# GpSimd's bias rows and bias table ahead of tile 5's low part of x

## The chip, the core and the metric

The kernel runs on one core of one Trainium2 chip. The metric is device time in microseconds; the time before is the median of three runs. An engine runs its instructions in order and starts one when the semaphores that it waits for have arrived, so the order written in a queue decides who stands behind whom.

## What is computed

```python
# x: (128, 32, 512), cond_128: (128, 128); cut to what matters
h = gelu(gelu(cond @ W0 + b0) @ W1 + b1)
att = softmax(h @ W2 + b2)                       # (128, 8)
agg_w = einsum('bk,koi->boi', att, weight)       # a 32 x 32 mixing matrix for each batch row
agg_b = att @ bias_k
y = einsum('boi,bih->boh', agg_w, x) + agg_b[:, :, None]
result = y @ W_base.T + b_base
ax = y @ A_w.T
probs = softmax(y @ router_w.T)                  # 8 experts
mixed = sum_e probs[e] * (ax @ cores[e])
out = x + result + 2 * mixed @ B_w.T
```

## The kernel before

Four batch rows of 32 channels fill 128 partitions: 32 tiles of 128 x 512, worked in 16 pairs (p is a pair, t a tile, h a half of the columns). The layer's order is turned round: first u = x W^T (512 outputs and 24 columns more, for A_w and the router), then the mixing matrix of the tile from the left. Every fp32 product is made from three products of fp32r halves, so each operand has a high part (_h) and a low part (_l): for x, for u, for the mixing matrices A, for z.

For a tile the work passes through the engines like this. SP loads x. VectorE transposes it (transpose_x), ScalarE rounds the high part (high_x), GpSimd subtracts for the low part (low_x; VectorE does tiles 0 to 2). TensorE makes product(t, 0) and product(t, 1); ScalarE and VectorE take them out as u_h and u_l (high_u, low_u). TensorE mixes (mix_first, mix_second) with A_h and A_l. Those come from GpSimd (mixing_terms makes the sum over 8 kernels, mixing_blocks spreads it to ablk), ScalarE (high_matrices rounds A_h) and GpSimd again (low_matrices). Then VectorE adds the bias table sbias to the small columns, ScalarE takes the exponentials, VectorE makes z (routed), TensorE transposes z (z_transposes), multiplies with the cores (core_pair, weights core_h and core_hl) and adds the tail, whose rows 96 to 98 are the bias rows that GpSimd copies from bias_rows to tail_s (bias_rows_of). VectorE adds x and SP stores.

All orders are written out by hand, one list for each engine. What matters here:

- GpSimd, start-up (lines 408 to 429): mixing matrices of pair 0, terms of pair 1, low_x(3), blocks of pair 1, low_x(4), low_matrices(1), low_x(5), the bias rows of pair 0, the bias table sbias for tiles 4 to 31. Then the loop from pair 2 on (line 430): mixing_matrices(p), low_x(2p + 2), low_matrices(p), low_x(2p + 3), bias_rows_of(p - 1). The table's first user is VectorE's small_columns(2) in the pass p = 3 (line 867); tiles 0 to 3 have a table of VectorE's own (line 974).
- ScalarE, loop from p = 2: high_u(2p, 0), high_mT, high_x(2p + 2), exps, high_u(2p, 1), exps, high_matrices(p), high_x(2p + 3), high_u(2p + 1, 0), high_u(2p + 1, 1), high_zT. high_matrices(2) waits for GpSimd's ablk, and high_u(5, 0) is behind it.
- VectorE: low_x, transposes, core_hl's low part (line 996), then the loop of low_u, low_mT, small_columns, transpose_x, final, routed.
- TensorE, loop from p = 2: product(2p, 0), core_pair(p - 2), the mixing, product(2p, 1), the tail of tile 2p - 4, product(2p + 1, 0), the tail of tile 2p - 3, product(2p + 1, 1), z_transposes(p - 1). product(t, 0) waits for u_l of (t - 1, 0) and for the low part of x of tile t: product(6, 0) so for low_u(5, 0) and low_x(6).
- SP brings the three bias rows (line 289) after VectorE's aggb_hl.

Of the kernel before, what the change touches and what calls it, by code (L numbers as in the profile page):

```python
# [16 lines left out]
def adaln_ffn(nc, x, cond, W0, b0, W1, b1, W2, b2, weight, bias_k, W_base, b_base, A_w, B_w,  # L17
# [41 lines left out]
    with ExitStack() as ctx:  # L59
# [6 lines left out]
        def sem(name):  # L66
            return ctx.enter_context(nc.semaphore(name))
# [131 lines left out]
        def u_ps_of(t, h):  # L199
# [35 lines left out]
        xT_ps, xT_ok, xT_h_ok, xT_ld_ok, xT_lp_ok = (  # L235
            sem("xT_ps"), sem("xT_ok"), sem("xT_h_ok"), sem("xT_ld_ok"), sem("xT_lp_ok"))
# [91 lines left out]
        def _(pool):  # L328
            def low_x(t):
                pool.wait_ge(xT_h_ok, t + 1)  # L330
                pool.tensor_tensor(xT_l[:, t % TBUFS], xT[:, t % 2], xT_h[:, t % TBUFS].bitcast(F32),  # L331
                                   ALU.subtract).then_inc(xT_lp_ok, 1)
# [24 lines left out]
            def mixing_matrices(p):  # L357
                mixing_terms(p)
                mixing_blocks(p)

            def low_matrices(p):

                pool.wait_ge(ah_ok, p + 1)
                pool.tensor_tensor(A_l[:, p % ABUFS].rearrange("p n t -> p (n t)"),  # L364
                                   ablk[:].rearrange("p n s o -> p (n s o)"),
                                   A_h[:, p % ABUFS].rearrange("p n t -> p (n t)").bitcast(F32),
                                   ALU.subtract).then_inc(al_ok, 1)

            def bias_rows_of(p):
                if p == 0:  # L370
                    pool.wait_ge(rows_back, 16 * 3)
                wait_past(pool, tail_ps, 2 * p - 2)
                pool.tensor_copy(tail_s[BIAS:BIAS + 3, p % 2].rearrange("p n t -> p (n t)"),
                                 bias_rows[BIAS:BIAS + 3, p * 2 * P:(p + 1) * 2 * P]).then_inc(brow_ok, 1)
# [28 lines left out]
            for n in range(2):  # L403
# [14 lines left out]
            pool.wait_ge(xT_lp_ok, 2)  # L418
            low_matrices(1)
            pool.wait_ge(al_ok, 2)  # L420
            low_x(5)
            pool.wait_ge(xT_lp_ok, 3)
            bias_rows_of(0)
            pool.wait_ge(brow_ok, 1)
            pool.wait_ge(wsum_s_ok, 1)
# [1 line left out]
            pool.tensor_tensor(sbias[:, S0:TILES], aggb_col[:, S0:TILES].unsqueeze(2).to_broadcast([P, TILES - S0, SM]),  # L427
                               wsum_s[:].unsqueeze(1).to_broadcast([P, TILES - S0, SM]), ALU.mult).then_inc(sbias_p_ok, 1)
            pool.wait_ge(sbias_p_ok, 1)
            for p in range(2, PAIRS):  # L430
                pool.wait_ge(brow_ok, p - 1)
                mixing_matrices(p)
                if p < PAIRS - 1:
                    pool.wait_ge(ablk_ok, p + 1)
                    low_x(2 * p + 2)
                    pool.wait_ge(xT_lp_ok, 2 * p)
                    low_matrices(p)
                    pool.wait_ge(al_ok, p + 1)
                    low_x(2 * p + 3)
                    pool.wait_ge(xT_lp_ok, 2 * p + 1)  # L440
                else:
                    low_matrices(p)
                    pool.wait_ge(al_ok, p + 1)
                bias_rows_of(p - 1)
# [614 lines left out]
```

## Time and profile before

| | us |
|---|---|
| median of three runs | 160.94 |
| the three runs | 158.39, 160.94, 161.4 |
| the profiled execution | 158.68 |
| its span in the profile | 156.9 |

| engine | busy us | share of the span |
|---|---|---|
| TensorE, matmuls | 148.3 | 95% |
| TensorE, weight loads | 144.7 | 92% |
| VectorE | 132.4 | 84% |
| GpSimd | 117.1 | 75% |
| ScalarE | 77.5 | 49% |

The span is the time from the first to the last instruction in the profiled execution; 1.8 us of its device time lie around it. A share is an average over stages that have different limits, so it says where to look and not what a change is worth: for that the chain that ended last and the waits in one stretch are read. The granted clock of TensorE stood at its full level in all 40 slices of the page.

### The profile page before, as it was taken

What the parts mean: (1) busy time and instruction counts of PE and PEld (TensorE: products, weight loads), DVE (VectorE), ACT (ScalarE), POOL (GpSimd) and SP (SyncE); (2) the same over time, 40 slices, a digit from 0 to 9 for tenths busy, and PEclk for the clock granted to TensorE, in tenths of its full rate; (3) what the DMA queues carried; (4) which work ended last, traced back from release to release, by engine and by line L of the source; (5) the groups of instructions that cost most, each with busy time, mean ns of one, the idle gap of its engine ahead of it and who ended that gap; (6) DMA issues with size and microseconds to landing.
All of it is one profiled execution on the core that took longest, in us unless ns stands there. A gap on an engine that the chain in (4) does not pass through costs nothing.

```text
span 156.9 us, 3627 instructions
## 1 busy us (share of the span) xinstructions
PE 148.3 (95%) x1160; PEld 144.7 (92%) x1160; DVE 132.4 (84%) x274; ACT 77.5 (49%) x236; POOL 117.1 (75%) x162
## 2 busy tenths in 40 slices
PE   6989899995999999999999999999999999998991
PEld 5779799895999999999999999999999999997990
DVE  3584978992999989999998999999999999967781
ACT  3585748634445545463627264545445454634421
POOL 7774596499999999879797978879787878795100
PEclk9999999999999999999999999999999999999999
DMA  4999914199989292929375665648342516030315
GB/s 72 274 275 193 200 23 142 40 309 214 257 272 257 85 281 109 255 101 261 124 231 178 203 198 195 205 168 240 107 165 77 191 65 205 13 131 0 134 45 222
DMA packets 27552, 26.34 MB, mean 168 GB/s; under 512 B 2756, under 2 KB 18884, under 8 KB 27534
## 3 DMA queue, kind: packets, MB, share of 16 engines
q1 hardware_dynamic: 26764, 25.87, 58.2%
q8 instruction: 9, 0.15, 0.4%
q0 software_dynamic: 192, 0.11, 0.4%
q10 hardware_dynamic: 578, 0.14, 0.4%
q14 instruction: 9, 0.07, 0.2%
HBM read 17.67 MB, written 8.39 MB: 166 GB/s over the span
## 4 chain that ended last, share of the span: by engine, by line
PE 82%; DVE 6%; POOL 4%; ACT 2%; issue 2%; DVEq 0%; POOLq 0%; ACTq 0%
PE banks L476 54%; PE banks L487 14%; PE banks L544 4%; PE banks L553 2%; PE pz L525 2%; DVE z L880 2%; DVE WT_l L836 1%; PE pz L533 1%; PE banks L558 1%; DVE u_l L836 1%; PE pz L534 1%; POOL sbias L427 1%; POOL xT_l L331 1%; ACT xT_h L693 1%; ACT u_h L699 1%
## 5 line engine op out<-in xcount | busy, mean ns | idle before, releaser
L476 PE MATMUL banks<-WT_h,xT_h 128*128 128x280 f32 (+1 forms) x256 | 75.1, 293 | 2.4 <-DVE u_l L836 2.0
L476 PE MATMUL banks<-WT_l,xT_h 128*128 128x280 f32 (+1 forms) x256 | 73.2, 286 | 0.0
L476 PE MATMUL banks<-WT_h,xT_l 128*128 128x280 f32 (+1 forms) x256 | 73.1, 285 | 0.0
L476 PEld LDWEIGHTS banks<-WT_h,xT_h 128*128 128x128 f32 x256 | 48.1, 188 | 3.4 <-DVE u_l L836 2.6
L699 ACT ACTIVATE u_h<-banks 128x280 fp32r<-128x280 f32 (+1 forms) x64 | 25.1, 393 | 49.0 <-PE banks L476 48.7
L476 PEld LDWEIGHTS banks<-WT_l,xT_h 128*128 128x128 f32 x256 | 48.2, 188 | 0.0
L476 PEld LDWEIGHTS banks<-WT_h,xT_l 128*128 128x128 f32 x256 | 48.1, 188 | 0.0
L331 POOL TENSOR_TENSOR xT_l<-xT,xT_h 128x512 fp32r<-128x512 f32 x29 | 37.7, 1299 | 4.7 <-ACT xT_h L693 2.6
L836 DVE TENSOR_TENSOR u_l<-banks,u_h 128x280 fp32r<-128x280 f32 (+1 forms) x64 | 27.5, 430 | 9.1 <-ACT u_h L699 8.5
L845 DVE STREAM_TRANSPOSE xT<-x_re 128x512 f32<-128x512 f32 x30 | 33.2, 1106 | 0.3 <-issue 0.3
L880 DVE SCALAR_TENSOR_TENSOR z<-small,rinv,eprob 128x128 f32<-128x128 f32 x32 | 25.5, 835 | 1.6
L364 POOL TENSOR_TENSOR A_l<-ablk,A_h 128x256 fp32r<-128x256 f32 x16 | 11.9, 742 | 11.3 <-ACT A_h L704 11.0
L337 POOL TENSOR_TENSOR term<-kwrep,attcol 128x512 f32<-128x512 f32 x16 | 16.8, 1050 | 4.0 <-ACT attcol L768 2.8
L693 ACT ACTIVATE xT_h<-xT 128x512 fp32r<-128x512 f32 x30 | 18.7, 625 | 1.4 <-DVE xT L845 1.3
L487 PE MATMUL banks<-u_h,A_h 128*128 128x280 f32 (+1 forms) x64 | 18.8, 293 | 0.0
L487 PE MATMUL banks<-u_h,A_l 128*128 128x280 f32 (+1 forms) x64 | 18.3, 286 | 0.0
L487 PE MATMUL banks<-u_l,A_h 128*128 128x280 f32 (+1 forms) x64 | 18.2, 285 | 0.0
L898 DVE TENSOR_TENSOR out_sb<-banks,x_sb 128x512 f32<-128x512 f32 x26 | 17.6, 677 | 0.0
L710 ACT ACTIVATE eprob<-small,nmax 128x8 f32<-128x8 f32 x32 | 9.4, 295 | 9.8 <-DVE nmax L872 9.8
L341 POOL TENSOR_TENSOR term<-term 128x256 f32<-128x256 f32 x16 | 12.0, 748 | 1.3
L544 PE MATMUL banks<-tail_w,tail_s 128*128 128x256 f32 x64 | 12.8, 284 | 0.0
L487 PEld LDWEIGHTS banks<-u_h,A_h 128*128 128x128 f32 x64 | 12.1, 189 | 0.1
(126 smaller groups left out, 200.9 us busy)
## 6 DMA issues: line engine op xcount, KB each, us to landing
x_sb<-in_x_dram SPq DMA_DIRECT2D x32, 256.0 KB, 3.3
out_dram<-out_sb SPq DMA_DIRECT2D x31, 256.0 KB, 2.0
x_re<-in_x_dram SPq DMA_DIRECT2D x60, 128.0 KB, 3.9
Wb_sb<-in_L_ffn_W_base_dram SPq DMA_DIRECT2D x4, 256.0 KB, 4.1
W_sb<-in_L_cond_W_dram SPq DMA_DIRECT2D x2, 64.0 KB, 2.4
out_dram<-out_sb ACTq DMA_DIRECT2D x1, 128.0 KB, 2.2
out_dram<-out_sb SPq DMA_DIRECT2D x1, 128.0 KB, 2.3
cond_sb<-in_cond_dram SPq DMA_DIRECT2D x1, 64.0 KB, 2.3
```

The costliest lines, as they stand in the source:

```text
L331: pool.tensor_tensor(xT_l[:, t % TBUFS], xT[:, t % 2], xT_h[:, t % TBUFS].bitcast(F32), ALU.subtract).then_inc(xT_lp_ok, 1)
L337: pool.tensor_tensor(term[:], kwrep[:].unsqueeze(1).to_broadcast([P, 2, KC, CH]), attcol[:, 2 * p:2 * p + 2, :].unsqueeze(3).to_broadcast( ...
L341: pool.tensor_tensor(flat[:, :, 0:4 * CH], flat[:, :, 0:4 * CH], flat[:, :, 4 * CH:8 * CH], ALU.add).then_inc(half_ok, 1)
L476: last = pe.matmul(u_ps_of(t, h), a[:, t % TBUFS, c, :], w[:, c, h, 0:COLS[h]], start=(c == 0 and n == 0), stop=(c == DC - 1 and n == 2))
L487: last = pe.matmul(banks[:, bank, 0:COLS[h]], left[:, a, n, :], right[:, t % UBUFS, h, 0:COLS[h]], start=(m == 0), stop=(m == 2))
L544: last = pe.matmul(banks[:, bank, 0:OH], tail_s[:, t // 2 % 2, t % 2, :], tail_w[:, h * OH:(h + 1) * OH], start=False, stop=True, skip_gro ...
L693: act.activation(xT_h[:, t % TBUFS], xT_ps_of(t) if t < EARLY else xT[:, t % 2], ACT.Copy).then_inc(xT_h_ok, 1)
L699: act.activation(u_h[:, t % UBUFS, h, 0:COLS[h]], u_ps_of(t, h), ACT.Copy).then_inc(u_h_ok, 1)
L836: return dve.tensor_tensor(out_, whole, high.bitcast(F32), ALU.subtract)
L845: dve.transpose(xT[:, t % 2].rearrange("p c (s i) -> p c s i", s=SPT), x_re[:, slot:slot + SPT].rearrange("p s (d c) -> p c s d", c=DC)).t ...
L880: dve.scalar_tensor_tensor(out=z[:, n], in0=small[:, n, 0:R].unsqueeze(1).to_broadcast([P, E, R]), scalar=rinv[:, n:n + 1], in1=eprob[:, n ...
L898: dve.tensor_tensor(out_sb[:, t % OBUFS, :].rearrange("p (h o) -> p h o", h=2), banks[:, t % 4:r1_bank(t) + 1:r1_bank(t) - t % 4, 0:OH], x ...
```

## The change

On GpSimd, in the start-up, low_x(5) and the wait for its end move from ahead of the bias rows of pair 0 to behind the bias table. Nothing else differs.

```diff
@@ -418,8 +418,6 @@
             pool.wait_ge(xT_lp_ok, 2)
             low_matrices(1)
             pool.wait_ge(al_ok, 2)
-            low_x(5)
-            pool.wait_ge(xT_lp_ok, 3)
             bias_rows_of(0)
             pool.wait_ge(brow_ok, 1)
             pool.wait_ge(wsum_s_ok, 1)
@@ -427,6 +425,8 @@
             pool.tensor_tensor(sbias[:, S0:TILES], aggb_col[:, S0:TILES].unsqueeze(2).to_broadcast([P, TILES - S0, SM]),
                                wsum_s[:].unsqueeze(1).to_broadcast([P, TILES - S0, SM]), ALU.mult).then_inc(sbias_p_ok, 1)
             pool.wait_ge(sbias_p_ok, 1)
+            low_x(5)
+            pool.wait_ge(xT_lp_ok, 3)
             for p in range(2, PAIRS):
                 pool.wait_ge(brow_ok, p - 1)
                 mixing_matrices(p)
```

## Rows read from the trace of the kernel before

**Rows 1.** The page: the chain that ended last, shares of the span by engine.

```profile
PE 82%; DVE 6%; POOL 4%; ACT 2%; issue 2%; DVEq 0%; POOLq 0%; ACTq 0%
```

**Rows 2.** Waits of TensorE, 28 to 140 us: total, times, longest us.

```profile
PE banks L476 <- DVE u_l L836: 2.0, 2, 1.6
```

**Rows 3.** Busy time by stretch: length, each engine's busy us (instructions), clock, DMA share, GB/s.

```profile
47.22:139.19 91.97, 91.97 (x750) 91.97 (x751) 86.45 (x166) 45.68 (x144) 77.72 (x102) 1.00 0.54 169
```

**Rows 4.** The chain that ended last, in order of time: start us, us, what.

```profile
29.17 0.64 ACT xT_h L693
...
33.19 1.06 POOL term L337
...
36.20 0.62 POOL ablk L353
...
37.78 0.30 ACT u_h L699
...
38.10 0.46 DVE u_l L836
```

**Rows 5.** Timeline of GpSimd: start us, us, instruction, idle before and its releaser.

```profile
27.25 0.73 POOL L364 TENSOR_TENSOR A_l<-ablk,A_h 128x256 fp32r<-128x256 f32 x1 [0.64 <-ACT A_h L704]
29.95 1.29 POOL L331 TENSOR_TENSOR xT_l<-xT,xT_h 128x512 fp32r<-128x512 f32 x1 [1.97 <-ACT xT_h L693]
31.30 0.40 POOL L373 CAST tail_s<-bias_rows 3x256 fp32r<-3x256 f32 x1
31.78 1.33 POOL L427 TENSOR_TENSOR sbias<-aggb_col,wsum_s 128x672 f32<-128x672 f32 x1
...
36.89 1.26 POOL L331 TENSOR_TENSOR xT_l<-xT,xT_h 128x512 fp32r<-128x512 f32 x1
...
44.47 1.29 POOL L331 TENSOR_TENSOR xT_l<-xT,xT_h 128x512 fp32r<-128x512 f32 x1
```

**Rows 6.** VectorE: all z's (ns shortest, median, longest), then its timeline.

```profile
L880 DVE SCALAR_TENSOR_TENSOR z<-small,rinv,eprob x32: 344/685/1444, 25.1 to 148.9; 128x128 f32<-128x128 f32 x32
...
20.27 0.59 DVE L974 TENSOR_TENSOR sbias<-aggb_col,wsum_s 128x96 f32<-128x96 f32 x1
...
29.70 0.15 DVE L836 TENSOR_TENSOR core_hl<-cores_sb,core_h 128x16 fp32r<-128x16 f32 x1
...
34.25 1.09 DVE L880 SCALAR_TENSOR_TENSOR z<-small,rinv,eprob 128x128 f32<-128x128 f32 x2
...
44.51 2.21 DVE L880 SCALAR_TENSOR_TENSOR z<-small,rinv,eprob 128x128 f32<-128x128 f32 x2
46.65 0.44 DVE L836 TENSOR_TENSOR u_l<-banks,u_h 128x280 fp32r<-128x280 f32 x1
```

**Rows 7.** Timeline of TensorE, matmuls (PE) and weight loads (PEld).

```profile
29.91 0.36 PE L533 MATMUL pz<-zT_h,core_hl 128*96 128x256 f32 x1
...
33.02 0.29 PE L476 MATMUL banks<-WT_h,xT_h 128*128 128x280 f32 x1
...
36.58 0.38 PE L525 MATMUL pz<-ident,z 128*128 128x128 f32 x2
38.61 0.40 PE L476 MATMUL banks<-WT_h,xT_h 128*128 128x280 f32 x1 [1.65 <-DVE u_l L836]
...
47.14 0.19 PEld L476 LDWEIGHTS banks<-WT_h,xT_h 128*128 128x128 f32 x1 [0.16 <-DVE u_l L836]
...
138.81 0.38 PE L525 MATMUL pz<-ident,z 128*128 128x128 f32 x2
...
138.95 0.37 PE L476 MATMUL banks<-WT_h,xT_h 128*128 128x280 f32 x1
```

**Rows 8.** Waits of GpSimd, 36 to 140 us: total, times, longest us.

```profile
POOL A_l L364 <- ACT A_h L704: 7.2, 9, 0.8
```

**Rows 9.** SP's issue of the bias rows, and their time from issue to landing.

```profile
21.77 1.88 SPq L289 DMA_DIRECT2D bias_rows<-aggb_hl  x3
...
DMA to landing us min/median/max: 2.2/2.2/2.2
```

## The prediction

> **What bounds the kernel now.** I read the chain that ended last first: 82% of the span is TensorE, so any time that can be won is a place where that chain leaves TensorE [rows 1]. Next the waits of TensorE from 28 us to 140 us: there are two, both for VectorE's low half of u, 2.0 us together, the longer 1.6 us [rows 2]. From 47.22 to 139.19 us TensorE is busy for all of its 91.97 us [rows 3]. So between the start-up and the last pairs there is one hole. It lies at 36.96 to 38.61 us, ahead of product(6, 0) [rows 7].
>
> The chain in order of time tells who digs it [rows 4]. Going back from 38.61: low_u(5, 0) on VectorE (38.10), high_u(5, 0) on ScalarE (37.78), then high_x(7), and ScalarE had been standing at high_matrices(2), which waits for GpSimd's ablk of pair 2 (36.20 + 0.62 = 36.82). high_u(5, 0) is merely queued behind that wait: its product was finished long before. GpSimd came to pair 2 late (33.19), since ahead of it stood low_x(5), the bias rows and the bias table; and low_x(5) itself waited for high_x(5), which ended at 29.17 + 0.64 = 29.81. GpSimd's own rows show it: it ends low_matrices(1) at 27.25 + 0.73 = 27.98, stands idle for 1.97 us, starts low_x(5) at 29.95, then copies the bias rows (31.30, 0.40) and makes the table (31.78, 1.33) [rows 5].
>
> **The change, step by step.** No instruction is added, removed or resized. Two go ahead of a third, on GpSimd alone.
>
> 1. What moves into the hole. The copy and the table take 0.40 + 1.33 = 1.73 us, and each instruction of GpSimd starts about 0.08 us after the one before (31.30 + 0.40 to 31.78), so 1.89 us with both gaps [rows 5]. The idle time ahead of low_x(5) is 1.97 us. They fit, with 0.08 us left. After: copy at about 28.05, table 28.53 to 29.86, low_x(5) at 29.94, against 29.95 before. So low_x(5) doesn't get later, and TensorE, which reads it from 33.02 on [rows 7], has 1.8 us to spare either way.
>
> 2. Are their inputs there? The table needs wsum_s and aggb_col, which VectorE's own table for tiles 0 to 3 had at 20.27 us [rows 6]. The copy needs the three rows that SP's queue brings: their issues fill 21.77 to 23.65 us and each lands 2.2 us after its issue [rows 9]. Even counted from the end of the last, 25.9 us, that is 2.1 us ahead of 28.05. Cost nothing. Nor is a DMA queue moved past: GpSimd issues none in this stretch, and SP waits for none of the three instructions.
>
> 3. What comes earlier. Pair 2's terms start at 31.24 + 0.08 = 31.32 us instead of 33.19: 1.87 us earlier. Their length was 36.82 - 33.19 = 3.63 us [rows 4], so ablk of pair 2 is ready at 34.95. ScalarE is idle there and repeats its steps: 1.79 us from ablk to TensorE (36.82 to 38.61). u's low half is then ready for TensorE at 36.74.
>
> 4. Where TensorE is by then. Its z transposes of pair 1 start at 36.58. Where nothing is late a product follows these by 0.14 us (138.81 to 138.95), so TensorE is free at 36.72 [rows 7]. The two meet: TensorE's stall of 38.61 - 36.72 = 1.89 us shrinks to 36.74 - 36.72 = 0.02 us. low_x(6), which product(6, 0) wants too, ended at 36.89 + 1.26 = 38.15 and now ends at 36.28 [rows 5]. This gives 1.87 us.
>
> 5. What the table now lies beside. At 29.70 VectorE makes core_hl's low part out of two SBUF tensors [rows 6], and GpSimd was idle then; now the table runs until 29.86. That such pairs cost something shows in the z's: the shortest of 32 took 0.34 us, the longest 1.44, and the two at 44.51 took 2.21 together just as GpSimd's low x ran (44.47, 1.29) [rows 5, 6]. The lower bound is nothing; the upper bound is a wait until the table ends, 29.86 - 29.70 = 0.16 us. TensorE wants core_hl at 29.91 and core_hl ended at 29.85 [rows 6, 7], so 0.1 us of it reaches TensorE. I take 0.07, near the upper end, since the z's look like one waiting for the whole of the other. The Trainium skill, SBUF — State Buffer, "Who interferes with whom", says just this: a VectorE instruction with two SBUF inputs and a GpSimd one that reads SBUF exclude each other for a whole instruction; by it the sum would have 0.1 here, and the trace of z agrees.
>
> 6. The z's of pair 1. They ran at 34.25, 1.09 us for two [rows 6]; after the change GpSimd does ablk and low_x(6) beside them, not terms. At best 1.09 us again, at worst 2.21. From 34.35 the worst ends at 36.56. The low half of u follows a z's end with no gap (44.51 + 2.21 = 46.72, next start 46.65, 0.44 long) and would be done at 36.93, TensorE going on at 36.98: 0.24 us worse. Taken as nothing, because a GpSimd instruction of 0.6 us and then one of 1.3 would have to catch both z's fully; the 0.24 stays in the range.
>
> 7. Further on. All engines shift by nearly the same amount, so the small stall at 47.14 (0.16 us, [rows 7]) may stay or vanish: 0 to 0.16 us of gain, taken as nothing. From there on TensorE has no hole and carries the shift to the end. x tiles are fetched well ahead; the waits of [rows 2] name no DMA.
>
> Sum: 1.87 - 0.07 = 1.8 us. The profiled execution took 158.68 us, so 156.9. The three runs shown have a median of 160.94 and reach from 158.39 to 161.4; the profiled one lies 2.26 us below the median, near the fastest. The same saving off the median gives 160.94 - 1.8 = 159.1 us, a ratio of 0.989. That is my number.
>
> **Rivals.**
>
> A. Part of it is given back by VectorE (step 6 at its worst, with step 5's 0.16): gain 1.87 - 0.16 - 0.24 = about 1.5 us, 159.4. For it: the z's at 44.51. Against: it needs two full hits.
>
> B. It does nothing: the bias rows' DMA is late and low_x(5) waits behind it. It pays nothing if the rows land at 29.9 (29.9 + 1.89 + 1.29 + 0.08 = 33.2, the old start of pair 2); by [rows 9] they land 4 us before. 160.9.
>
> C. Slower: the new phase between GpSimd and VectorE puts every later pair's z's at 2.21 us. At 44.51 that length cost TensorE 0.16 us of stall; in 12 more passes 1.92 us, which turns 1.8 us of gain into 0.1 of loss, 161.1. It decides where a pass costs over 0.15. Against: from 47.22 on TensorE had no stall [rows 3] although the median z of 32 took twice the shortest [rows 6], and GpSimd waits for ScalarE's A_h there (9 times, 7.2 us [rows 8]), so its phase is set by TensorE's pace and not by its lead, and only the first passes can change.
>
> **How the numbers follow.** Forecast (gain 1.6 to 2.0) 0.76; A 0.12; B 0.05; C 0.04; the rest 0.03 for something that no row shows. Two per cent, about what a measurement of this kernel can tell from no change, is 3.2 us; no case reaches it in either direction, and only the scatter of the runs, 3.0 us between lowest and highest, can carry it there: faster 0.10, same 0.86, slower 0.04. The range goes from the fast end, 158.39 - 2.0 = 156.4, to the median with B, 160.9.
>
> **What would show it.** In the changed kernel's trace: GpSimd with almost no idle time between low_matrices(1) and pair 2, the table ending near 29.9; low_x(5) still starting at about 29.95; pair 2's terms at 31.3; ScalarE's A_h of pair 2 near 35.0; TensorE's wait for u_l ahead of product(6, 0) under 0.3 us; a span near 155.1. It is wrong if GpSimd waits ahead of the bias copy, if low_x(5) comes later than 30.2, if TensorE still stands over 0.5 us near 37, or if a later stall of TensorE between 47 and 137 us appears that wasn't there.

## The result and the profile after

| | before | after |
|---|---|---|
| median, us | 159.73 (4 runs, 158.39 to 161.4) | 156.55 (4 runs, 156.38 to 156.6) |
| profiled execution, us | 158.68 | 156.59 |
| its span, us | 156.9 | 154.8 |

The changed kernel takes 0.988 of the time of before (95% interval 0.986 to 0.9899), 1.9 us less. Two of the four runs of before were disturbed ones, 2.5 to 3.0 us above its undisturbed 158.4 to 158.5, and the ratio leaves such runs out.

The chain that ended last, from the page of the changed kernel, shares of the span by engine:

```profile
PE 88%; DVE 4%; ACT 3%; issue 2%; DVEq 0%; POOL 0%; POOLq 0%; ACTq 0%
```

GpSimd had 4% of the chain in [rows 1] and has none now; TensorE went from 82 to 88%. The timeline of GpSimd, against [rows 5]:

```profile
27.10 0.73 POOL L364 TENSOR_TENSOR A_l<-ablk,A_h 128x256 fp32r<-128x256 f32 x1 [0.65 <-ACT A_h L704]
27.90 0.40 POOL L373 CAST tail_s<-bias_rows 3x256 fp32r<-3x256 f32 x1
28.38 1.33 POOL L425 TENSOR_TENSOR sbias<-aggb_col,wsum_s 128x672 f32<-128x672 f32 x1
29.81 1.30 POOL L331 TENSOR_TENSOR xT_l<-xT,xT_h 128x512 fp32r<-128x512 f32 x1
31.19 1.05 POOL L337 TENSOR_TENSOR term<-kwrep,attcol 128x512 f32<-128x512 f32 x1
...
34.08 0.61 POOL L353 TENSOR_TENSOR ablk<-term,bmask 128x256 f32<-128x256 f32 x1
34.77 1.29 POOL L331 TENSOR_TENSOR xT_l<-xT,xT_h 128x512 fp32r<-128x512 f32 x1
```

The 1.97 us of idle time are gone; no row from 27.90 to pair 2's low_x(6) at 34.77 carries an idle bracket. low_x(5) starts at 29.81, where it stood at 29.95, and pair 2's terms at 31.19 instead of 33.19. This execution was already 0.14 us ahead at 28 us (product(4, 0) at 28.05 against 28.19), which is scatter of the start-up; 1.86 us are the change.

ScalarE, VectorE and TensorE in the same stretch:

```profile
34.72 0.42 ACT L704 ACTIVATE A_h<-ablk 128x256 fp32r<-128x256 f32 x1 [1.56 <-POOL ablk L353]
35.05 0.62 ACT L693 ACTIVATE xT_h<-xT 128x512 fp32r<-128x512 f32 x1
35.57 0.38 ACT L699 ACTIVATE u_h<-banks 128x280 fp32r<-128x280 f32 x1
...
29.57 0.16 DVE L836 TENSOR_TENSOR core_hl<-cores_sb,core_h 128x16 fp32r<-128x16 f32 x1
...
34.12 2.09 DVE L880 SCALAR_TENSOR_TENSOR z<-small,rinv,eprob 128x128 f32<-128x128 f32 x2
36.13 0.43 DVE L836 TENSOR_TENSOR u_l<-banks,u_h 128x280 fp32r<-128x280 f32 x1
...
36.45 0.38 PE L525 MATMUL pz<-ident,z 128*128 128x128 f32 x2
36.62 0.39 PE L476 MATMUL banks<-WT_h,xT_h 128*128 128x280 f32 x1
...
44.85 0.38 PE L525 MATMUL pz<-ident,z 128*128 128x128 f32 x2
45.03 0.40 PE L476 MATMUL banks<-WT_h,xT_h 128*128 128x280 f32 x1
```

product(6, 0) starts 0.17 us after the z transposes, 0.03 us more than the 0.14 of a place without a wait; in [rows 7] it was 2.03 us. u_h(5, 0) is done at 35.95, but u_l(5, 0) starts at 36.13 only: what stands last there now is VectorE's pair of z's, not ScalarE. The waits of TensorE from 28 to 140 us, against the 2.0 us of [rows 2]:

```profile
PE banks L476 <- DVE u_l L836: 0.3, 1, 0.3
```

This one lies ahead of product(4, 0), at 28.05, and was there before. The 2.1 us of span add up like this: 0.14 us of scatter ahead of 28 us; 1.85 us at product(6, 0), which is 38.61 - 36.62 = 1.99 less that 0.14; and another 0.12 us at product(8, 0), at 47.14 before and 45.03 now. From there both kernels run alike.

### The profile page after: what moved, and what is told of

Its sections match the earlier page's. It is cut to its first block, busy times and chain, and to the rows that moved or that the text cites. A ratio compares the mean times of both kernels' runs of the same rounds, so it can differ in the third digit from the quotient of the medians.

```text
span 154.8 us, 3627 instructions
## 1 busy us (share of the span) xinstructions
PE 147.8 (96%) x1160; PEld 144.4 (93%) x1160; DVE 133.2 (86%) x274; ACT 77.5 (50%) x236; POOL 117.0 (76%) x162
## 4 chain that ended last, share of the span: by engine, by line
PE 88%; DVE 4%; ACT 3%; issue 2%; DVEq 0%; POOL 0%; POOLq 0%; ACTq 0%
PE banks L476 59%; PE banks L487 15%; PE banks L544 5%; PE pz L525 2%; PE banks L553 2%; DVE z L880 2%; PE pz L533 1%; PE pz L534 1%; DVE WT_l L836 1%; ACT L753 1%; DVE u_l L836 1%; ACT WT_h L726 1%; PE banks L558 1%; PE banks L518 1%; ACT u_h L699 1%
## 5 line engine op out<-in xcount | busy, mean ns | idle before, releaser
L845 DVE STREAM_TRANSPOSE xT<-x_re 128x512 f32<-128x512 f32 x30 | 33.2, 1106 | 0.3 <-issue 0.3
L880 DVE SCALAR_TENSOR_TENSOR z<-small,rinv,eprob 128x128 f32<-128x128 f32 x32 | 26.2, 859 | 1.6
```

What stands on the lines that cost most here:

```text
L845: dve.transpose(xT[:, t % 2].rearrange("p c (s i) -> p c s i", s=SPT), x_re[:, slot:slot + SPT].rearrange("p s (d c) -> p c s d", c=DC)).t ...
L880: dve.scalar_tensor_tensor(out=z[:, n], in0=small[:, n, 0:R].unsqueeze(1).to_broadcast([P, E, R]), scalar=rinv[:, n:n + 1], in1=eprob[:, n ...
```

## The experiments

**The two parts one by one, and one of them twice.** Copy only, on the kernel before (line 421):

```diff
-            low_x(5)
-            pool.wait_ge(xT_lp_ok, 3)
             bias_rows_of(0)
             pool.wait_ge(brow_ok, 1)
+            low_x(5)
+            pool.wait_ge(xT_lp_ok, 3)
```

> Only the copy of the bias rows goes ahead of low_x(5); the table stays behind it. Theory (the chain from GpSimd's terms of pair 2 through ScalarE's queue sets TensorE's start of product(6, 0)): low_x(5) still starts near 29.9 us, pair 2's terms start 0.48 us earlier than before, TensorE's stall ahead of product(6, 0) falls from 1.9 to about 1.4 us, time 0.48 us (0.3%) below before. Rival (only the whole block ahead of the loop matters, or something else than this chain gave the 1.9 us): no change from before, or more than 1 us.

Table only, on the changed kernel: the copy goes behind low_x(5).

```diff
-            bias_rows_of(0)
-            pool.wait_ge(brow_ok, 1)
...
             low_x(5)
             pool.wait_ge(xT_lp_ok, 3)
+            bias_rows_of(0)
+            pool.wait_ge(brow_ok, 1)
```

> Only the bias table goes ahead of low_x(5); the copy of the bias rows stays behind it. Theory: pair 2's terms start 1.41 us earlier than before, TensorE still stalls about 0.5 us ahead of product(6, 0), time 1.4 us (0.9%) below before. Together with the run with the copy alone it gives the whole gain of 1.9 us. Rival: the two parts do not add up, because VectorE's z's of pair 1 take the place of GpSimd's chain before all is won.

Both, with the table made twice:

```diff
             pool.wait_ge(sbias_p_ok, 1)
+            pool.tensor_tensor(sbias[:, S0:TILES], ..., ALU.mult).then_inc(sbias_p_ok, 1)
+            pool.wait_ge(sbias_p_ok, 2)
             low_x(5)
```

> The changed kernel with the bias table made twice ahead of low_x(5), 1.41 us more on GpSimd. If the idle time is used up (0.08 us left by the rows of before), low_x(5) starts 1.3 to 1.4 us later and TensorE's product(6, 0) too: time 1.3 to 1.4 us above the changed kernel (157.9). If there was still room, less than 1 us.

| kernel | pair 2's terms start | product(6, 0) starts | between | median us | ratio to before (95%) |
|---|---|---|---|---|---|
| before | 33.19 | 38.61 | 5.42 | | |
| copy only | 32.73 | 38.02 | 5.29 | 157.93 | 0.9959 (0.9946 to 0.9971) |
| table only | 31.93 | 37.37 | 5.44 | 157.38 | 0.9918 (0.9905 to 0.9931) |
| both | 31.19 | 36.62 | 5.43 | 156.55 | 0.988 (0.986 to 0.9899) |
| both, table twice | 32.66 | 37.95 | 5.29 | 158.04 | 0.9962 (0.995 to 0.9974) |

TensorE's start follows GpSimd's at 5.3 to 5.4 us in all five. 0.0041 and 0.0082 of 158.4 us are 0.65 us (0.48 was expected) and 1.3 us (1.4 was expected), together 1.95 us, and both together gave 0.012, 1.9 us: the parts add up, within their intervals. The second table costs 158.04 - 156.55 = 1.5 us, the expected 1.3 to 1.4 and a little more: no room is left. The rivals of these runs fall.

Two of the five are 0.13 us shorter from the terms to product(6, 0). In the other three VectorE's pair of z's stands in the way, and not in the same place. GpSimd before, GpSimd in the changed kernel, and GpSimd with the table only:

```profile
34.31 0.88 POOL L341 TENSOR_TENSOR term<-term 128x256 f32<-128x256 f32 x1
...
32.32 0.74 POOL L341 TENSOR_TENSOR term<-term 128x256 f32<-128x256 f32 x1
33.14 0.46 POOL L344 TENSOR_TENSOR term<-term 128x128 f32<-128x128 f32 x1
33.68 0.32 POOL L347 TENSOR_TENSOR term<-term 128x64 f32<-128x64 f32 x1
...
34.42 0.47 POOL L347 TENSOR_TENSOR term<-term 128x64 f32<-128x64 f32 x1
```

Before, z's that began at 34.25 lengthen the second term from 0.74 to 0.88 us. With the table only, z's that began at 34.35 lengthen the fourth from 0.32 to 0.47 us. In the changed kernel no term is lengthened, but u_l(5, 0) waits for the z's until 36.13, though u_h(5, 0) is done at 35.95.

**How long two SBUF inputs wait.** VectorE's low part of core_hl well inside the table:

```diff
             low_zT(0)
+            dve.wait_ge(core_h_ok, 2)
+            low(core_hl[:, R:2 * R], cores_sb[:], core_h[:, 0:R]).then_inc(core_l_ok, 1)
             low_u(3, 1)
-            dve.wait_ge(core_h_ok, 2)
-            low(core_hl[:, R:2 * R], cores_sb[:], core_h[:, 0:R]).then_inc(core_l_ok, 1)
```

> The changed kernel, with VectorE's low part of core_hl (two SBUF inputs, 16 columns) moved ahead of low_u(3, 1), into the middle of GpSimd's table (28.4 to 29.7 us). If the two exclude each other for a whole instruction: it starts near 29.2 us and takes about 0.5 us instead of 0.16, low_u(3, 1) comes 0.4 us later, the core product near 29.8 waits 0 to 0.1 us; time within 0.1 us of the changed kernel since low_u(3, 1) is wanted late. If they only share: it takes 0.15 to 0.2 us.

GpSimd and VectorE in this run:

```profile
28.52 1.33 POOL L425 TENSOR_TENSOR sbias<-aggb_col,wsum_s 128x672 f32<-128x672 f32 x1
...
29.37 0.50 DVE L836 TENSOR_TENSOR core_hl<-cores_sb,core_h 128x16 fp32r<-128x16 f32 x1
29.80 0.41 DVE L836 TENSOR_TENSOR u_l<-banks,u_h 128x256 fp32r<-128x256 f32 x1
```

An instruction of 16 columns, 0.15 us long alone, takes 0.50 us and ends at 29.87, 0.02 us after the table (28.52 + 1.33 = 29.85). The table keeps its 1.33 us. So it is a wait for the end of the other instruction, and the one that came later pays. The lengthened terms above show the same the other way round: there the z's had begun 0.06 and 0.07 us earlier, and GpSimd's term paid. The Trainium skill, SBUF — State Buffer, "Who interferes with whom", states this exclusion, and the two ends 0.02 us apart agree. The median, 156.58 us (0.9879, 0.9862 to 0.9895), is that of the changed kernel: low_u(3, 1) is wanted late.

**Without the collision at pair 0.** On the changed kernel, and on the kernel before:

```diff
+            pool.wait_ge(z_ok, 2)
             low_x(4)
             pool.wait_ge(xT_lp_ok, 2)
```

> The changed kernel, and GpSimd waits for VectorE's two z's of pair 0 before low_x(4). Theory (z with two SBUF inputs stands still while GpSimd reads SBUF): the z's near 25 us take 0.7 us together instead of 1.66, GpSimd's low_x(4) starts near 25.6 instead of 25.05 and still ends ahead of A_h of pair 1, VectorE reaches low_u(3, 0) up to 0.6 us earlier, TensorE's wait ahead of product(4, 0) (0.3 us and 0.3 us of start-up of a weight load) goes; time 0.4 to 0.6 us below the changed kernel (156.0). Rival: ScalarE's tail_w holds VectorE anyway, and nothing is won (156.5).

> The kernel before (old order), and GpSimd waits for VectorE's two z's of pair 0 before low_x(4). In the run with this wait on the changed kernel the z's took 0.61 us instead of 1.66 and the transposition of tile 5 came 0.6 us earlier, with no gain in the end. In the old order low_x(5) is the first thing behind low_matrices(1) and waits for ScalarE's high part of that tile. Theory (what bounds the old kernel there is the arrival of that high part): low_x(5), pair 2's terms and TensorE's product(6, 0) all come 0.5 to 0.6 us earlier, time 158.0 against 158.5 for the fast runs of before. Rival: no gain, as in the changed kernel.

On the changed kernel 156.7 us (0.988, 0.9867 to 0.9893): nothing is won, so the rival held. Its reason explains only a part: ScalarE's tail_w held VectorE for 0.45 us, and product(4, 0) came earlier all the same. GpSimd, VectorE and TensorE there:

```profile
25.82 1.29 POOL L331 TENSOR_TENSOR xT_l<-xT,xT_h 128x512 fp32r<-128x512 f32 x1 [1.26 <-DVE z L881]
...
28.50 1.32 POOL L426 TENSOR_TENSOR sbias<-aggb_col,wsum_s 128x672 f32<-128x672 f32 x1
...
25.07 0.61 DVE L881 SCALAR_TENSOR_TENSOR z<-small,rinv,eprob 128x128 f32<-128x128 f32 x2
26.14 0.68 DVE L987 SCALAR_TENSOR_TENSOR tail_w<-banks,tail_w 16x512 fp32r<-16x512 f32 x1 [0.45 <-ACT tail_w L794]
...
29.08 0.77 DVE L837 TENSOR_TENSOR core_hl<-cores_sb,core_h 128x16 fp32r<-128x16 f32 x1
...
27.59 0.38 PE L477 MATMUL banks<-WT_h,xT_h 128*128 128x280 f32 x1
...
29.91 0.36 PE L534 MATMUL pz<-zT_h,core_hl 128*96 128x256 f32 x1 [0.53 <-DVE core_hl L837]
```

The z's fell from 1.66 to 0.61 us and product(4, 0) starts at 27.59 instead of 28.05. But core_hl then comes at 29.08, in the middle of the table, waits for its end at 29.82, and TensorE stands 0.53 us ahead of the core product. On the kernel before, whose table is not there yet, the same edit gives 157.93 us (0.9962, 0.9948 to 0.9975), 0.5 to 0.6 us less:

```profile
29.34 1.30 POOL L331 TENSOR_TENSOR xT_l<-xT,xT_h 128x512 fp32r<-128x512 f32 x1 [1.37 <-ACT xT_h L694]
```

low_x(5) starts at 29.34 behind the earlier high part, and product(6, 0) at 38.00. This shows that the arrival of ScalarE's high part of tile 5 set the old order's pace there.

**What bounds the changed kernel next.** The z's first, and core_hl right behind them:

```diff
+            pool.wait_ge(z_ok, 2)
             low_x(4)
...
             routed(0)
+            dve.wait_ge(core_h_ok, 2)
+            low(core_hl[:, R:2 * R], cores_sb[:], core_h[:, 0:R]).then_inc(core_l_ok, 1)
...
             low_u(3, 1)
-            dve.wait_ge(core_h_ok, 2)
-            low(core_hl[:, R:2 * R], cores_sb[:], core_h[:, 0:R]).then_inc(core_l_ok, 1)
```

> The changed kernel with GpSimd's wait for the z's of pair 0 and with VectorE's low part of core_hl right behind these z's, out of the table's way. Theory: TensorE starts product(4, 0) at 27.6 and the core product at 29.3 without a wait, 0.6 us ahead of the changed kernel; but GpSimd still ends its table at 29.8 and starts pair 2's terms at 31.3, so TensorE stalls about 0.5 us ahead of product(6, 0) and the time is that of the changed kernel (156.5, within 0.2). Rival (core_hl's 0.5 us stall was all that the run with the wait alone lost): 156.0.

156.55 us (0.9876, 0.9859 to 0.9893). TensorE no longer waits at the core product, but

```profile
35.64 0.38 PE L526 MATMUL pz<-ident,z 128*128 128x128 f32 x2
36.41 0.40 PE L477 MATMUL banks<-WT_h,xT_h 128*128 128x280 f32 x1 [0.39 <-DVE u_l L837]
```

the stall is back ahead of product(6, 0): the z transposes are 0.8 us earlier than in the changed kernel, product(6, 0) only 0.2. GpSimd's queue from the table to pair 2 is the bound again. So the 0.53 us ahead of the core product did not hold the time alone: without them the kernel is no faster. Then the table itself, in two parts, the second of them in the pass of pair 7 (bias_table is the old instruction for a range of tiles):

```diff
+    S1 = 18
...
-            pool.tensor_tensor(sbias[:, S0:TILES], ..., ALU.mult).then_inc(sbias_p_ok, 1)
+            bias_table(S0, S1)
...
                     pool.wait_ge(xT_lp_ok, 2 * p)
+                    if p == 7:
+                        bias_table(S1, TILES)
+                        pool.wait_ge(sbias_p_ok, 2)
                     low_matrices(p)
...
+                elif p == S1 // 2:
+                    dve.wait_ge(sbias_p_ok, 2)
```

> The changed kernel with the table in two parts: tiles 4 to 17 where it was, tiles 18 to 31 in pair 7's pass, where GpSimd waits for ScalarE's A_h anyway. Theory: low_x(5) still waits for ScalarE's high part near 29.7, so pair 2's terms start at the same 31.2 and nothing is won: 156.5, within 0.1. It shows that the table, whole, cost nothing on the path. Rival (the table's second half delayed something): 0.3 us or more faster.

> The changed kernel with both: GpSimd waits for the z's of pair 0 before low_x(4), and the table is made in two parts, the second in pair 7's pass. Theory: VectorE and TensorE are 0.5 to 0.6 us earlier from product(4, 0) on, the half table ends near 29.2 us, beside core_hl's low part only at its end, low_x(5) starts near 29.3 and pair 2's terms near 30.7, so product(6, 0) no longer stalls: time 0.5 to 0.6 us below the changed kernel (156.0). Rival (something else holds TensorE at 36 us, VectorE's z's of pair 1 at their longest): 156.3 or more.

The split alone: 156.66 us (0.9881, 0.9865 to 0.9896), nothing, since low_x(5) still waits until 29.95. Split and z's first: 156.14 us (0.9849, 0.9834 to 0.9864), its runs 155.97 to 156.18 where the split alone has 156.39 to 156.72 on the same chip. GpSimd, VectorE and TensorE:

```profile
28.51 0.76 POOL L371 TENSOR_TENSOR sbias<-aggb_col,wsum_s 128x336 f32<-128x336 f32 x1
29.34 1.30 POOL L332 TENSOR_TENSOR xT_l<-xT,xT_h 128x512 fp32r<-128x512 f32 x1
30.73 1.05 POOL L338 TENSOR_TENSOR term<-kwrep,attcol 128x512 f32<-128x512 f32 x1
...
74.25 0.76 POOL L371 TENSOR_TENSOR sbias<-aggb_col,wsum_s 128x336 f32<-128x336 f32 x1
75.08 0.74 POOL L365 TENSOR_TENSOR A_l<-ablk,A_h 128x256 fp32r<-128x256 f32 x1
...
29.09 0.20 DVE L845 TENSOR_TENSOR core_hl<-cores_sb,core_h 128x16 fp32r<-128x16 f32 x1
...
36.01 0.38 PE L534 MATMUL pz<-ident,z 128*128 128x128 f32 x2
36.17 0.40 PE L485 MATMUL banks<-WT_h,xT_h 128*128 128x280 f32 x1
```

product(6, 0) follows the z transposes by 0.16 us, so its stall is gone. The second half of the table lies where GpSimd waited for A_h (0.83 us in the changed kernel; the row behind it now has no idle bracket) and costs nothing. This is the fastest of all kernels here, 0.4 us ahead of the change.

**The cover of the bias rows (rival B).** SP's issues of them go behind those of tail_w, on both orders:

```diff
             sp.wait_ge(aggb_hl_ok, 2)
-            for r, part in enumerate((0, 1, 0)):
-                sp.dma_start(bias_rows[BIAS + r:BIAS + r + 1, :],
-                             aggb_hl[:, part, :].bitcast(F32)).then_inc(rows_back, 16)
...
+            for r, part in enumerate((0, 1, 0)):
+                sp.dma_start(bias_rows[BIAS + r:BIAS + r + 1, :],
+                             aggb_hl[:, part, :].bitcast(F32)).then_inc(rows_back, 16)
             for t in range(4, XBUFS):
```

> The changed kernel, with SP's three issues of the bias rows moved behind those of tail_w, so that they land near 33.3 us instead of 25.5. Theory of rival B: the copy waits until 33.3, low_x(5) ends near 36.5 and pair 2's terms start near 36.6, 5.4 us later than in the changed kernel; time about 3.5 us above before (162). If the DMA's arrival does not matter: 156.5.

> The kernel before, with the same late bias rows (landing near 33.3 us). low_x(5) stands ahead of the wait and is made at 29.95 as before; the copy and the table follow at 33.3, pair 2's terms at 35.2, 2.0 us later than before: time about 2.0 us above before (160.5). With the run of the changed order and late rows it gives what the old order protects: low_x(5)'s place in the queue is worth about 1.4 us then.

The changed order: 162.0 us (1.0219, 1.0204 to 1.0235), as expected. The old order: 161.29 us (1.0172, 1.0115 to 1.0229), its profiled execution 160.62, against the expected 160.5; product(6, 0) starts at 40.56, 1.95 us later than before. Its four runs are two pairs: 160.24 and 160.62 us with a mean granted clock of 1.00, 161.95 and 162.17 us with one of 0.989. Only a run of the first pair (160.62) has a trace, so it is not shown that the lower clock makes the difference. GpSimd's copy and TensorE with the changed order:

```profile
33.25 0.39 POOL L373 CAST tail_s<-bias_rows 3x256 fp32r<-3x256 f32 x1 [5.60 <-DMA bias_rows<-aggb_hl]
...
36.53 0.57 PE L476 MATMUL banks<-WT_h,xT_h 128*128 128x280 f32 x1 [2.15 <-POOL xT_l L331]
```

So rival B's mechanism is real and acts as it was priced (33.2 + 1.89 + 1.29 + 0.08 = 36.46, where pair 2's terms start in this run), only the rows were not late: a copy that waits for a DMA holds low_x(5), and with it the changed order ends 2.2% above before instead of 1.2% below. Most of that is the lateness itself, which costs the old order 1.7%. Between the two orders with late rows the changed one is 1.20 us later at product(6, 0) (41.76 against 40.56) and 1.22 us longer in the profiled execution; 1.4 us were expected.

**The z's of pair 1.**

```diff
+                    if p == 2:
+                        pool.wait_ge(z_ok, 4)
                     low_x(2 * p + 2)
```

> The changed kernel, and GpSimd waits for the two z's of pair 1 before low_x(6). Theory: the z's near 34.1 us take about 0.95 us instead of 2.09, low_u(5, 0) is then released by ScalarE's u_h and not by the z's, low_x(6) ends near 36.3 us, just ahead of TensorE; the time stays within 0.1 us of the changed kernel because there only 0.03 us of stall was left at product(6, 0). Rival (the z's at 2.09 us hide a stall that matters): 0.1 to 0.3 us faster.

156.52 us (0.9871, 0.9854 to 0.9888). The z's take 0.98 us, u_l(5, 0) is released by ScalarE at 36.12 instead of 36.13 by the z's, and the time is the same. But low_x(6) and TensorE are later than was expected:

```profile
35.37 1.30 POOL L331 TENSOR_TENSOR xT_l<-xT,xT_h 128x512 fp32r<-128x512 f32 x1 [0.54 <-ACT A_h L706]
...
36.57 0.38 PE L527 MATMUL pz<-ident,z 128*128 128x128 f32 x2
36.81 0.37 PE L478 MATMUL banks<-WT_h,xT_h 128*128 128x280 f32 x1
```

low_x(6) ends at 36.67 and not near 36.3, and product(6, 0) follows the z transposes by 0.24 us instead of 0.17. So this run puts one late input in the place of another and does not settle the rival alone. It falls by the changed kernel's own trace: there product(6, 0) starts 0.03 us above a place without a wait, so the 2.09 us hide no more than that at this place.

## Why the prediction was right, and where it missed

The saving was forecast at 1.8 us, a ratio of 0.989; measured 0.988, 1.9 us.

1. Held. Copy and table fill the idle time; low_x(5) moved by nothing once the 0.14 us of scatter are taken off. The copy started right behind low_matrices(1) (step 2), and the late rows show what it costs when it can't.
2. Step 3 held: 1.87 us forecast, 1.86 measured for pair 2's terms, and the five kernels of the table show that TensorE follows them. That the way from there to product(6, 0) kept its length (5.42 us before, 5.43 now) is partly luck. From the terms' start to ablk's end it took 3.50 us (31.19 to 34.69) and not the 3.63 carried over, as no z lengthened a term; from there to product(6, 0) it took 1.93 us and not 1.79, as u_l stood behind the z's. The two cancel.
3. Step 4 held: TensorE and u_l meet within 0.03 us (forecast 0.02). What stands last is another, though: step 4 has ScalarE's chain, the trace has the z's.
4. Step 5 was mis-sized. I took 0.07 us; core_hl took 0.16 us instead of 0.15 and TensorE lost about 0.02. It came at 29.57 and ended at 29.73, 0.02 us after the table (29.71). In the two runs where it lies deeper in the table it takes 0.50 and 0.77 us and ends 0.02 and 0.03 us after it. So the wait is not added to the instruction's own 0.15 us, as the step had it, but runs beside it.
5. Step 6 failed in its choice. I held two full hits on the z's for unlikely and took nothing; they came, 2.09 us against 1.09. What I took for their price, 0.24 us, didn't come: u_l was ready at 36.56 and not at 36.93. Of the difference 0.14 us are the scatter, which moved TensorE as well. The rest, 0.23 us, is a start 0.09 us earlier than a late core_hl would have given, a pair 0.12 us shorter than the 2.21 of the worst case, and 0.02 us in what follows. So u_l was just in time by three small margins, and no row of before could have promised them. Rival A's length was real and its loss was not.
6. Step 7 took nothing for the small stall at product(8, 0); the distance from the z transposes to it fell from 0.30 to 0.18 us, a gain of 0.12 us. This and step 5's 0.05 us are what the two profiled executions show above the 1.8 us.
7. Rival C did not show: TensorE's only wait from 28 to 140 us is the one at 28.05, though the z's of pair 2 took 2.09 us again. All 32 z's together took 26.2 us against 25.5 before.
8. The last step, from the saving to the time, missed most. I took 1.8 us off the median of the three runs and said 159.1; the measured median is 156.55, 2.55 us lower and near the low end of the range. The sum against the profiled execution's own time, 156.9, lay within 0.35 us. What failed was the base: the median of those three runs, 160.94, lay 2.5 us above the fastest of them, and the profiled execution, at 158.68, was the better one.

## What to carry to other kernels

In an engine's hand-written queue, look for the instruction with idle time ahead of it, and for work behind it whose inputs are long there: moving that work up gains its whole length as far as the idle time and the slack of the next engine reach; here 1.89 us of work went into 1.97 us of idle time. The price is that the moved work may collide with what ran beside the idle time and may wait for something itself; both have to be looked up. With the bias rows late, the changed order was 1.2 us slower than the old one, where it is 1.9 us faster with the rows in time. Behind a stall that is removed the next one may lie within some hundredths of a microsecond, as here, and only two edits together (the z's first and half the table) won more.

## What the runs showed of the hardware

A VectorE instruction with two SBUF inputs, as small as 128x16, waits for the end of a running GpSimd instruction that reads SBUF: 16 columns took 0.15 us alone, 0.50 and 0.77 us when they came 0.5 to 0.7 us ahead of that end. Where the VectorE instruction began first, by 0.06 and 0.07 us, the GpSimd one was the longer: 0.88 us instead of 0.74, and 0.47 instead of 0.32. The z's show what a pair can lose (0.61 us for two without GpSimd beside them, 2.09 with).

In the changed order with late rows TensorE stood 1.29 us ahead of the tail at 33.90 and 2.15 us ahead of product(5, 0), and then ran at a lower granted clock. Busy time by stretch of that run (length, then PE, PEld, DVE, ACT, POOL, granted clock, DMA share, GB/s):

```profile
33.90:36.40 2.50, 0.47 (x2) 0.27 (x2) 0.00 (x0) 0.00 (x0) 2.40 (x2) 0.92 1.03 338
36.50:39.60 3.10, 3.07 (x14) 3.10 (x15) 2.78 (x6) 0.00 (x0) 2.79 (x5) 0.53 1.27 214
39.60:41.90 2.30, 2.30 (x21) 2.15 (x20) 0.65 (x2) 1.47 (x4) 2.14 (x3) 1.00 1.11 264
```

The granted clock of 0.53 is about the lower of the two levels, 1.2 GHz, and the chain of that run gives 3.08 us for product(5, 0), 1.5 us more than the 1.55 us of such a product elsewhere. It cost nothing at product(6, 0), as pair 2's chain on GpSimd set that start (terms at 36.46, product(6, 0) 5.30 us later, as in the runs with the copy only and with the table twice).

The old order with late rows had a stall as long, and its profiled execution kept its clock. TensorE there:

```profile
40.56 0.40 PE L476 MATMUL banks<-WT_h,xT_h 128*128 128x280 f32 x1 [2.23 <-DVE u_l L836]
```

From 40.5 to 43.6 us its granted clock is 1.00. The stall of 1.65 us in the kernel before had left the clock at 1.00 too. So the length of the last stall alone does not tell; in the run whose clock fell TensorE had worked for only 0.47 us between its two stalls. Why the one lowered it and the others did not stays open.
